# Attention over a masked image tower: TensorE's outer loop written out, local probabilities in a tile of their own, turned maxima copied by two engines

## The chip, the cores and the metric

The kernel runs on one core of a Trainium2 chip. The metric is the device time of one execution in microseconds (us), the median of three runs. TensorE (PE) multiplies matrices, VectorE (DVE) and ScalarE (ACT) work element by element, GpSimd (POOL) copies here, SyncE (SP) issues the DMAs. Each engine takes its own instructions in order; semaphores tie them together.

## The reference, cut to what matters

A convolution stage gives 8 batches of 4096 tokens with 64 channels. Then comes attention with 8 heads of 8 channels, under a mask that lets a query see the keys within 16 positions and, further away, only the keys marked as rich in information. A mixture of experts follows.

```python
local = jnp.abs(pos[None, :] - pos[:, None]) < 16
mask = jnp.where(local[None, :, :] | high_info[:, None, :], 0.0, -1e10)
attn = jnp.einsum('bhid,bhjd->bhij', q, k) * scale + mask[:, None, :, :]
attn = jax.nn.softmax(attn, axis=-1)
out = jnp.einsum('bhij,bhjd->bhid', attn, v)
```

## The kernel before

Three parts run one after the other: convolution, norms and projections; `attend`; the router and the experts. The change touches `attend` alone.

The marked keys of a batch are packed together, so attention is computed over `n` blocks of 256 packed keys (`n` is read at run time, 4 or more) plus a band of local keys. The work is cut into **units**: one unit is 512 queries (a tile `T`, 8 to a batch) times one group `g` of four heads (two groups). There are 8 x 8 x 2 = 128 units. Each unit has two passes over the keys. The first finds the row maxima: PE multiplies into `ps_m`, DVE reduces (`maxima_block`, four to a block of 256 keys, and `maxima_windows` for the band). The second computes `exp(score - maximum)` and the sums: PE multiplies into `ps_s` (`score`), ACT takes the exponential into `probs` (`pair`), PE multiplies by the values into `ps_o` (`values`). The first pass of the next unit runs interleaved with the second pass of this one; `ahead` says that there is a next unit in the batch, `ahead2` that there is one after it.

The maxima reach the second pass as extra rows of the query tile `qe`: DVE splits them into three bf16 parts (`maxima_found`), PE turns them (`turn_maxima`) into rows 32 to 39 (head A) and 96 to 103 (head B) of one bank of `ps_s`, named `mt_b`, and they are copied from there into `qe` (`maxima_rows`). Each copy counts `s_row` up by one, and `local_first` on PE waits for two. It is then that the band's scores of the next unit are computed: a mask matmul into each bank (`local_mask`), then `local_scores`; ACT's `local` takes their exponentials, and PE's `local_values` multiplies them by the values `vl` much later. Before the change these exponentials go into the half `probs[0:96, 1]`, the tile that `values(1, ...)` of the unit before still reads.

The order on each engine is written out by hand. `schedule` runs, on each of PE, ACT, DVE and POOL, a loop over 8 batches; in each a `lead` (first pass of the batch's first unit, alone), a loop over 7 tiles with both groups in its body, and then the two units of the last tile. Inside a unit there is a further loop over key blocks. `Fori` is a loop at run time: a jump back, taken by the engine's sequencer.

Three semaphores matter: `s_pr` counts ACT's exponentials (banks free again), `s_pv` counts finished `values`, `s_mr` counts DVE's reductions.

Of the kernel before, what the change touches and what calls it, by code (L numbers as in the profile page):

```python
# [29 lines left out]
PRIME = 32  # L30


class Sems:
# [19 lines left out]
    def settle(self, eng):  # L53


        eng.sem_inc(self.passed, 1)  # L56
# [655 lines left out]
def attend(nc, d, keep):  # L712
    G, HG = 2, NH // 2
    Q = 512
    NQ = NTOK // Q
    UNITS = B * NQ * G
    QW, KW = 64, 96
# [3 lines left out]
    LOW, SPECIAL, TURNED, KR = 32, 16, 8, 64  # L721
# [6 lines left out]
    LOCAL_BANKS = [(2, 0), (1, 2)]  # L728
# [6 lines left out]
    with ExitStack() as ctx:  # L735
        sb = lambda n, s, t=FP32: ctx.enter_context(nc.sbuf_tensor("a_" + n, s, t))
        pb = lambda n, s, t=FP32: ctx.enter_context(nc.psum_tensor("a_" + n, s, t))
        sem = Sems(nc, ctx)
        settle = sem.settle
# [3 lines left out]
        qe = sb("qe", [128, G, 2, Q], BF16)  # L743
# [3 lines left out]
        ks = sb("ks", [128, 2, 2, CH], BF16)  # L747
        vs = sb("vs", [128, 2, HG * VW])
        probs = sb("probs", [128, 2, HG, Q])
        mx = sb("mx", [128, MAXIT + 1, HG * 4])  # L750
        nm = sb("nm", [128, 2, 2, 4])
        rest = sb("rest", [128, 2, 2, 4])
# [15 lines left out]
        ps_s = pb("ps_s", [128, 3, 512])  # L768
# [45 lines left out]
                self.eng.reg_add(self.reg_k, self.reg_k, self.n)  # L814
                self.eng.reg_add(self.reg_z, self.reg_z, self.n * 6)

        def schedule(eng, count, lead, unit):
            def one(T, g, ahead, ahead2):
                count.unit(T * G + g)
                unit(T, g, ahead, ahead2)  # L820
                count.unit_done(ahead, ahead2)

            with eng.Fori(0, B) as b:
                count.batch(b)
                lead(b)
                count.lead_done()
                with eng.Fori(0, NQ - 1) as q:
                    for g in range(G):
                        one(b * NQ + q, g, True, True)
                one(b * NQ + (NQ - 1), 0, True, False)  # L830
                one(b * NQ + (NQ - 1), 1, False, False)

# [125 lines left out]
        def _(pe):  # L958
# [109 lines left out]
            def unit(T, g, ahead, ahead2):  # L1068
# [4 lines left out]
                def local_values():  # L1073
                    pe.wait_ge(s_ot, PRIME + U + 1)
                    pe.wait_ge(s_vl, PRIME + (U + 1) * (16 * VL_DMAS))
                    pe.wait_ge(s_pr, pr + 4)
                    settle(pe)
                    for w in range(NW):
                        for h in range(HG):
                            last = mm(ps_o[32 * h:32 * h + VW, QW * w:QW * w + QW], vl[:, w, VW * h:VW * h + VW],  # L1080
                                      probs[0:KW, 1, h, QW * w:QW * w + QW], start=(w == 0), stop=False,
                                      skip_group_check=True)
                    last.then_inc(s_pvl, 1)

# [161 lines left out]
            for h in range(HG):  # L1246
                last = mm(ps_o[32 * h:32 * h + 32, :], part128[:, :], ot[:, :], start=True, stop=True)
            last.then_inc(s_o0, 1)
            schedule(pe, count, lead, unit)
            e = pe.snap(count.reg_e)  # L1250
            pe.wait_ge(s_ot, PRIME + UNITS + 1)
            pe.wait_ge(s_mr, e + (PRIME - 1))
# [9 lines left out]
        @block.scalar  # L1262
        def _(act):
            count = Count(act)

            def sums_out(U, pv):
                act.wait_ge(s_on, PRIME + U)
                act.wait_ge(s_pv, pv)
                settle(act)
                nc.scalar.copy(ot[:, :], ps_o[:, :]).then_inc(s_ot, 1)  # L1270

            def turned_out(T):
                act.wait_ge(s_ont, PRIME + T + 1)
                act.wait_ge(s_fin, PRIME + T)
                settle(act)
                nc.scalar.copy(ont[:, :], ps_m[0:D, 1, 0, :]).then_inc(s_onc, 1)

            def maxima_rows(U, g):
                act.wait_ge(s_mt, PRIME + U + 1)
                settle(act)  # L1280
                for hh in range(2):
                    r = slice(64 * hh + LOW, 64 * hh + LOW + TURNED)
                    nc.scalar.copy(qe[r, g, :, :].rearrange("p j n -> p (j n)"), mt_b[r, :]).then_inc(s_row, 1)  # L1283

            def lead(b):
                maxima_rows(b * (NQ * G), 0)

            def unit(T, g, ahead, ahead2):
                U = T * G + g
                n, pr, pv = count.n, count.pr, count.pv  # L1290

                def local(jj):
                    act.wait_ge(s_sc, pr + (2 * jj + 2))
                    settle(act)
                    if jj == 1:
                        act.sem_inc(s_loc, 1)
                    for hh in range(2):
                        nc.scalar.activation(probs[0:KW, 1, 2 * jj + hh, :], ps_s[0:KW, LOCAL_BANKS[jj][hh], :],  # L1298
                                             ACT.Exp).then_inc(s_pr, 1)

                def pair(it, p, banks):
                    c, jj = p // 2, p % 2
                    if jj == 0:
                        act.wait_ge(s_pv, pv + it * 2 + (c - 1))
                        if c == 1:
                            act.wait_ge(s_pvl, PRIME + U + 1)
                    for hh in range(2):
                        act.wait_ge(s_sc, pr + it * 8 + (2 * p + hh + 5))
                        settle(act)
                        nc.scalar.activation(probs[:, c, 2 * jj + hh, :], ps_s[:, banks[hh], :],  # L1310
                                             ACT.Exp).then_inc(s_pr, 1)

                act.wait_ge(s_pv, pv)
                local(0)
                sums_out(U, pv)
                local(1)
                for p in range(4):
                    pair(0, p, PAIR_BANKS[p])
                for p in range(2):
                    pair(1, p, PAIR_BANKS[p])  # L1320
                if g == 0:
                    turned_out(T)
                for p in range(2, 4):
                    pair(1, p, PAIR_BANKS[p])
                with act.Fori(2, n - 1) as it:
                    for p in range(4):
                        pair(it, p, PAIR_BANKS[p])
                end = n - 1
                for p in range(2):
                    pair(end, p, PAIR_BANKS[p])  # L1330
                pair(end, 2, END_BANKS[2])
                if ahead:
                    maxima_rows(U + 1, 1 - g)
                pair(end, 3, END_BANKS[3])

            act.wait_ge(s_o0, PRIME + 1)
            schedule(act, count, lead, unit)
            k = act.snap(count.reg_k)
            sums_out(UNITS, act.snap(k * 2 + PRIME))
            turned_out(B * NQ)  # L1340

        @block.vector
        def _(dve):
# [11 lines left out]
            def maxima_windows(e, j):  # L1355
                dve.wait_ge(s_mx, e + (PRIME + j + 1))
                settle(dve)
                v.tensor_reduce(mx[:, 0, :].rearrange("p (hh j s) -> p hh j s", hh=2, j=2)[:, :, j, :],  # L1358
                                ps_m[:, j, :, 0:4 * KW].rearrange("p hh (s n) -> p hh s n", s=4), AX.X, ALU.max
                                ).then_inc(s_mr, 1)  # L1360

            def maxima_block(e, it, m, slot, entries=1):
                dve.wait_ge(s_mx, e + (PRIME + 1))
                settle(dve)
                out = mx[:, ds(it + 1, 1), :].rearrange("p a (hh c) -> p (a hh) c", hh=2)[:, :, 2 * m:2 * m + 2]
                v.tensor_reduce(out, ps_m[:, slot, :, :].rearrange("p hh (i n) -> p hh i n", i=2), AX.X, ALU.max  # L1366
                                ).then_inc(s_mr, entries)

            def maxima_found(U):
# [11 lines left out]
                dve.wait_ge(s_mch, PRIME + U * 3 + 3)  # L1381
                v.tensor_tensor(part(2), rest[:, :, :, :], part(1), ALU.subtract).then_inc(s_mts, 1)

            def lead(b):
                n, e = count.n, count.e
                v.memset(mx[:, :, :], -3.0e38).then_inc(s_mlm, 1)
                dve.wait_ge(s_mlm, PRIME + b + 2)
                settle(dve)
                for j in range(2):
                    maxima_windows(e, j)  # L1390
                with dve.Fori(0, n) as it:
                    for m in range(4):
                        maxima_block(e + (it * 4 + (2 + m)), it, m, m % 2)
                dve.wait_ge(s_mr, e + (n * 4 + (2 + PRIME)))
                settle(dve)
                maxima_found(b * (NQ * G))
                for j in range(2):
                    maxima_windows(e + (n * 4 + 2), j)
                for m in range(4):
                    maxima_block(e + (n * 4 + (4 + m)), 0, m, m % 2)  # L1400

# [20 lines left out]
            def unit(T, g, ahead, ahead2):  # L1422
# [29 lines left out]
                if ahead2:  # L1452
                    for j in range(2):
                        maxima_windows(e + (n * 4 - 2), j)
                    for m in range(4):
                        maxima_block(e + (n * 4 + m), 0, m, m % 2)

            schedule(dve, count, lead, unit)
# [546 lines left out]
```

## Time and profile before

| | |
|---|---|
| median of 3 runs | 7639.18 us (7633.58 to 7642.79) |
| the profiled execution: its time, its span | 7631.2 us, 7629.5 us |
| `attend`, from its first unit to its last | 1447 to 6729 us |
| PE / DVE / ACT / POOL busy over the span | 78% / 64% / 56% / 28% |
| mean granted TensorE clock | 0.816 of full |

The profile page cuts the span in 40 slices and shows each engine's busy share in each, then the costliest groups of instructions with their mean time and the idle time before them. Its chain of work that ended last covers only the experts' part here, so for `attend` the timelines of single engines and the list of waits have to be read.

### The profile page before, as it was taken

To read this page: it belongs to the slowest core of one execution; us is meant where nothing else is said; L and a number is where in the kernel's file an instruction comes from. 1 tells how busy PE (TensorE), PEld (TensorE's weight loads), DVE (VectorE), ACT (ScalarE), POOL (GpSimd) and SP (SyncE) were. 2 spreads that over 40 slices of the span, in tenths; PEclk is the share of its full clock that TensorE was granted. 3 is DMA by queue.
4 is the path that set the end of the run, shared out by engine and by line. 5 is a ranking of instruction groups with operands and counts; after the bars stand their busy time and mean duration, and the time that the engine had idled before them with its cause. 6 is when DMAs were issued, how large, how long until landed. Compare 5 with 4: busy or idle time off the path is not lost. (4 is left out here: it accounts for less than half of the span.)

```text
span 7629.5 us, 216339 instructions
## 1 busy us (share of the span) xinstructions
PE 5920.2 (78%) x65070; PEld 2773.6 (36%) x65071; DVE 4847.6 (64%) x5231; ACT 4282.4 (56%) x7527; POOL 2130.2 (28%) x5154
## 2 busy tenths in 40 slices
PE   1321979488788888888888888888788888864997
PEld 1221657233333333333333333333333333332554
DVE  5565434477677767775775776777677577744554
ACT  0000545366577767775775676667577766742443
POOL 0002740122222222222222222222222222202888
PEclk6655555688789989898998898889899888976999
DMA  4531977311010101001110110111101011110000
GB/s 82 100 60 39 264 177 162 66 24 25 20 34 20 24 18 32 22 21 32 25 24 21 37 24 21 35 25 24 31 20 24 20 23 24 23 47 12 28 27 28
DMA packets 673628, 335.85 MB, mean 44 GB/s; under 512 B 536840, under 2 KB 611656, under 8 KB 672456
## 3 DMA queue, kind: packets, MB, share of 16 engines
q1 hardware_dynamic: 598984, 300.70, 17.7%
q10 hardware_dynamic: 65792, 16.78, 1.1%
q8 instruction: 556, 9.11, 0.5%
q0 software_dynamic: 8192, 8.40, 0.4%
q14 instruction: 104, 0.85, 0.0%
HBM read 186.35 MB, written 136.85 MB: 42 GB/s over the span
## 5 line engine op out<-in xcount | busy, mean ns | idle before, releaser
L1366 DVE TENSOR_REDUCE a_mx<-a_ps_m 128x1024 f32 (+1 forms) x2752 | 3229.6, 1220 | 1180.6 <-PE a_ps_m L984 1109.2
L1310 ACT ACTIVATE a_probs<-a_ps_s 128x512 f32<-128x512 f32 x5504 | 2972.1, 595 | 870.3 <-PE a_ps_s L1087 800.5
L1093 PE MATMUL a_ps_o<-a_probs,a_vs 128*9 128x256 f32 x22016 | 1778.1, 392 | 11.5 <-ACT a_probs L1310 10.7
L1087 PE MATMUL a_ps_s<-a_qe,a_ks 64*128 64x512 bf16 x5504 | 1312.7, 414 | 201.7 <-ACT a_probs L1298 122.1
L984 PE MATMUL a_ps_m<-a_km,a_qm 64*128 64x256 bf16 x11008 | 1271.4, 299 | 130.9 <-DVE a_mx L1366 92.2
L1497 POOL COPY a_ks<-a_kc 128x256 bf16 x1376 | 550.7, 400 | 2207.4 <-PE a_ps_s L1087 1340.7
L1491 POOL COPY a_km<-a_kc 128x256 bf16 x1392 | 557.0, 400 | 1454.8 <-PE a_ps_m L984 1179.8
L1087 PEld LDWEIGHTS a_ps_s<-a_qe,a_ks 64*128 64x128 bf16 x5504 | 354.5, 95 | 1350.0 <-issue 1014.1
L984 PEld LDWEIGHTS a_ps_m<-a_km,a_qm 64*128 64x128 bf16 x11008 | 549.2, 98 | 535.8 <-issue 356.1
L1093 PEld LDWEIGHTS a_ps_o<-a_probs,a_vs 128*9 128x9 f32 x22016 | 355.2, 89 | 545.4 <-issue 396.2
L1298 ACT ACTIVATE a_probs<-a_ps_s 96x512 f32<-96x512 f32 x512 | 275.8, 588 | 486.2 <-PE a_ps_o L1093 313.1
L1004 PE MATMUL a_ps_s<-a_band_k,a_identb 128*96 128x512 bf16 x512 | 221.8, 446 | 360.2 <-ACT a_qe L1283 136.8
L219 PE MATMUL df<-xn_all,shift 128*128 x128 | 63.4, 659 | 473.2 <-DVE xn_all L294 473.2
L1503 POOL COPY a_vs<-a_vc 128x36 f32 x1376 | 292.8, 213 | 405.8 <-PE a_ps_o L1093 393.9
L1358 DVE TENSOR_REDUCE a_mx<-a_ps_m 128x8 f32<-128x768 f32 x256 | 234.0, 953 | 210.4 <-PE a_ps_m L973 206.9
L1865 DVE TENSOR_TENSOR f_mix<-f_op,rw 128x384 f32<-128x384 f32 x256 | 141.5, 553 | 308.2 <-PE f_op L1947 306.0
L705 DVE TENSOR_TENSOR rest<-qk,part 128x512 f32<-128x512 f32 x128 | 88.7, 693 | 379.8 <-ACT part L652 379.8
L1920 ACT ACTIVATE f_a<-f_up,f_b 128x512 f32<-128x512 f32 x192 | 131.9, 687 | 302.9 <-PE f_up L1939 302.9
L685 PEld LDWEIGHTS vp<-wv,xt 65*128 65x128 f32 x1024 | 250.0, 334 | 132.3 <-issue 132.3
L628 POOL DMA_INDIRECT tokc_dram<-xn_all,pos x256 | 256.2, 1001 | 115.2 <-issue 115.2
L1891 POOL TENSOR_TENSOR f_tmp<-f_b,rw 128x384 f32<-128x384 f32 x256 | 204.1, 828 | 257.5 <-DMA f_b<-in_expert_b 257.5
L1283 ACT COPY a_qe<-a_ps_s 8x1024 bf16<-8x1024 bf16 x256 | 256.8, 1003 | 24.5 <-PE a_ps_s L999 12.2
(240 smaller groups left out, 6007.3 us busy)
## 6 DMA issues: line engine op xcount, KB each, us to landing
op_dram<-part SPq DMA_DIRECT2D x224, 256.0 KB
v_dram<-vt SPq DMA_DIRECT2D x64, 288.0 KB, 5.1
a_kl<-op_dram SPq DMA_DIRECT2D x256, 68.0 KB
op_dram<-part SPq DMA_DIRECT2D x32, 512.0 KB
a_qm<-op_dram SPq DMA_DIRECT2D x256, 64.0 KB, 1.9
a_qe<-op_dram SPq DMA_DIRECT2D x256, 64.0 KB, 1.9
xs<-in_x SPq DMA_DIRECT2D x16, 1008.0 KB
a_vl<-v_dram SPq DMA_DIRECT2D x128, 72.0 KB, 2.6
```

The source lines that it names most:

```text
L628: pool.indirect_dma_start(out=d["tokc_dram"], out_offset=bass.IndirectOffsetOnAxis(ap=pos[:, k:k + 1], axis=0), in_=xn_all[:, p, C + c * W ...
L685: last = nc.tensor.matmul(vp[:, c, VW * q:VW * q + VW], xt[:, c, 128 * q:128 * q + 128], wv[:, :, :].rearrange("c h e -> c (h e)"), start= ...
L984: last = mm(ps_m[:, slot, hh, ITER * i:ITER * i + ITER], qm[half(hh), g, j, 128 * sub:128 * sub + 128], km[half(hh), j, :], start=True, st ...
L1087: mm(ps_s[:, (banks or PAIR_BANKS)[p][hh], :], ks[half(hh), c, jj, :], qe[half(hh), g, jj, :], start=True, stop=True).then_inc(s_sc, 1)
L1093: last = mm(ps_o[32 * h:32 * h + VW, n0:n0 + Q // 2], vs[:, c, VW * h:VW * h + VW], probs[:, c, h, n0:n0 + Q // 2], start=False, stop=end, ...
L1283: nc.scalar.copy(qe[r, g, :, :].rearrange("p j n -> p (j n)"), mt_b[r, :]).then_inc(s_row, 1)
L1298: nc.scalar.activation(probs[0:KW, 1, 2 * jj + hh, :], ps_s[0:KW, LOCAL_BANKS[jj][hh], :], ACT.Exp).then_inc(s_pr, 1)
L1310: nc.scalar.activation(probs[:, c, 2 * jj + hh, :], ps_s[:, banks[hh], :], ACT.Exp).then_inc(s_pr, 1)
L1366: v.tensor_reduce(out, ps_m[:, slot, :, :].rearrange("p hh (i n) -> p hh i n", i=2), AX.X, ALU.max).then_inc(s_mr, entries)
L1491: g_.tensor_copy(km[:, j, :], kc[:, ds(count.b % 2, 1), 2 * g + j, ds(at * ITER, ITER)].rearrange("p a n -> p (a n)")).then_inc(s_stage, 1)
L1497: g_.tensor_copy(ks[:, c, :, :], kc[:, ds(count.b % 2, 1), 2 * g:2 * g + 2, ds(it * ITER + CH * c, CH)] .rearrange("p a j n -> p (a j) n") ...
L1503: g_.tensor_copy(vs[:, c, :], vc[:, ds((count.b % 2) * NCH + it * 2 + c, 1), HG * VW * g:HG * VW * (g + 1)].rearrange("p a v -> p (a v)")) ...
```

## The change

There are three edits.

- `schedule` gets a flag `straight`. PE passes it: its loop over the seven tiles of a batch is written out as 14 units in a row. The loop over batches and the loops over key blocks stay. ACT, DVE and POOL keep all their loops.
- The local exponentials go to a tile of their own, `probs_l`. ACT therefore waits, ahead of `local(0)`, for the `local_values` of the unit before (`s_pvl`) in place of the last `values` of the unit before (`s_pv`); the wait for `s_pvl` in `pair` is gone. `sums_out` keeps its wait for `s_pv`.
- `maxima_rows` on ACT copies head A's rows alone; DVE copies head B's, in `lead` after the two windows, in a unit after the first block of the pass after next.

```diff
+        probs_l = sb("probs_l", [KW, HG, Q])
...
-                with eng.Fori(0, NQ - 1) as q:
-                    for g in range(G):
-                        one(b * NQ + q, g, True, True)
+                if straight:
+                    for q in range(NQ - 1):
+                        for g in range(G):
+                            one(b * NQ + q, g, True, True)
+                else:
+                    with eng.Fori(0, NQ - 1) as q:
+                        for g in range(G):
+                            one(b * NQ + q, g, True, True)
...
-            schedule(pe, count, lead, unit)
+            schedule(pe, count, lead, unit, straight=True)
...
             def maxima_rows(U, g):
                 act.wait_ge(s_mt, PRIME + U + 1)
                 settle(act)
-                for hh in range(2):
-                    r = slice(64 * hh + LOW, 64 * hh + LOW + TURNED)
-                    nc.scalar.copy(qe[r, g, :, :].rearrange("p j n -> p (j n)"), mt_b[r, :]).then_inc(s_row, 1)
+                r = slice(LOW, LOW + TURNED)
+                nc.scalar.copy(qe[r, g, :, :].rearrange("p j n -> p (j n)"), mt_b[r, :]).then_inc(s_row, 1)
...
                     for hh in range(2):
-                        nc.scalar.activation(probs[0:KW, 1, 2 * jj + hh, :], ps_s[0:KW, LOCAL_BANKS[jj][hh], :],
+                        nc.scalar.activation(probs_l[:, 2 * jj + hh, :], ps_s[0:KW, LOCAL_BANKS[jj][hh], :],
                                              ACT.Exp).then_inc(s_pr, 1)
...
-                        if c == 1:
-                            act.wait_ge(s_pvl, PRIME + U + 1)
...
-                act.wait_ge(s_pv, pv)
+                act.wait_ge(s_pvl, PRIME + U)
                 local(0)
                 sums_out(U, pv)
                 local(1)
...
+            def maxima_rows(U, g):
+                dve.wait_ge(s_mt, PRIME + U + 1)
+                settle(dve)
+                r = slice(64 + LOW, 64 + LOW + TURNED)
+                v.tensor_copy(qe[r, g, :, :].rearrange("p j n -> p (j n)"), mt_b[r, :]).then_inc(s_row, 1)
...
                 if ahead2:
                     for j in range(2):
                         maxima_windows(e + (n * 4 - 2), j)
-                    for m in range(4):
+                    maxima_block(e + n * 4, 0, 0, 0)
+                if ahead:
+                    maxima_rows(U + 1, 1 - g)
+                if ahead2:
+                    for m in range(1, 4):
                         maxima_block(e + (n * 4 + m), 0, m, m % 2)
```

DVE, the end of a unit, before: two windows (L1358), then the four reductions of the first key block of the pass after next (L1366), and the loop's jump.

```order
L1356 ISA
L1358 TENSOR_REDUCE a_mx<-a_ps_m 128x2x4
L1356 REGISTER_ALU
L1358 TENSOR_REDUCE a_mx<-a_ps_m 128x2x4
L1363 ISA
L1366 TENSOR_REDUCE a_mx<-a_ps_m 128x2x2
L1363 ISA
L1366 TENSOR_REDUCE a_mx<-a_ps_m 128x2x2
L1363 ISA
L1366 TENSOR_REDUCE a_mx<-a_ps_m 128x2x2
```

The same place on DVE after the change (lines have moved by three: L1361 are the windows, L1369 the blocks, L1391 the copy).

```order
L1359 ISA
L1361 TENSOR_REDUCE a_mx<-a_ps_m 128x2x4
L1359 REGISTER_ALU
L1361 TENSOR_REDUCE a_mx<-a_ps_m 128x2x4
L1366 ISA
L1369 TENSOR_REDUCE a_mx<-a_ps_m 128x2x2
L1391 COPY a_qe<-a_ps_s 8x1024
L1366 ISA
L1369 TENSOR_REDUCE a_mx<-a_ps_m 128x2x2
L1366 ISA
L1369 TENSOR_REDUCE a_mx<-a_ps_m 128x2x2
```

The copy stands between the first and the second of the four reductions; two more follow it.

PE, the turn from the second unit of the loop's body back to the first, before: the last maxima block and `values`, the jump of `schedule` (L827). The rows behind it belong to the unit that follows the loop; the jump itself goes back to its like at the loop's head.

```order
L1093 MATMUL a_ps_o<-a_probs,a_vs 9x256 x4
L1239 REGISTER_ALU
L984 MATMUL a_ps_m<-a_km,a_qm 128x256 x4
L1093 MATMUL a_ps_o<-a_probs,a_vs 9x256 x4
L813 ISA
L827 COMPARE_AND_BRANCH
L802 ISA
L1004 MATMUL a_ps_s<-a_band_k,a_identb 96x512
L1154 ISA
```

The same turn on PE after the change (L1010 is the mask, L1099 `values`, L990 the maxima).

```order
L1099 MATMUL a_ps_o<-a_probs,a_vs 9x256 x4
L1245 REGISTER_ALU
L990 MATMUL a_ps_m<-a_km,a_qm 128x256 x4
L1099 MATMUL a_ps_o<-a_probs,a_vs 9x256 x4
L814 ISA
L1010 MATMUL a_ps_s<-a_band_k,a_identb 96x512
L1160 ISA
L1010 MATMUL a_ps_s<-a_band_k,a_identb 96x512
L1016 MATMUL a_ps_s<-a_qe,a_kl 96x64 x16
```

The jump is gone and the next unit's mask follows directly. On ACT the order of the work stays as it was, with one copy in place of two and other waits.

## Rows read from the trace of the kernel before

**Rows 1.** The page: the span, and one group of POOL

```profile
span 7629.5 us, 216339 instructions
...
L1497 POOL COPY a_ks<-a_kc 128x256 bf16 x1376 | 550.7, 400 | 2207.4 <-PE a_ps_s L1087 1340.7
```

**Rows 2.** Busy time by stretch: the units of `attend`, first to last

```profile
core 0: us, PE busy (x) PEld busy (x) DVE busy (x) ACT busy (x) POOL busy (x), PEclk, DMA share, GB/s
1447.00:6729.00 5282.00, 4531.73 (x59112) 1883.41 (x59112) 3699.89 (x3949) 3607.03 (x6473) 1287.67 (x4131) 0.88 0.12 25
```

**Rows 3.** Timeline of PE, turn from group 0 to 1: start, length, work, idle

```profile
3018.24 0.39 PE L1004 MATMUL a_ps_s<-a_band_k,a_identb 128*96 128x512 bf16 x1 [1.10 <-ACT a_qe L1283]
...
3020.75 0.62 PE L1093 MATMUL a_ps_o<-a_probs,a_vs 128*9 128x256 f32 x8
...
3022.75 0.55 PE L1010 MATMUL a_ps_s<-a_qe,a_kl 64*96 64x64 bf16 x16
3024.23 0.39 PE L1087 MATMUL a_ps_s<-a_qe,a_ks 64*128 64x512 bf16 x2 [0.93 <-ACT a_probs L1298]
```

**Rows 4.** Timeline of ACT, the same turn, with a stretch of steady work ahead

```profile
3004.30 4.51 ACT L1310 ACTIVATE a_probs<-a_ps_s 128x512 f32<-128x512 f32 x8 [0.20 <-PE a_ps_s L1087]
...
3016.07 2.03 ACT L1283 COPY a_qe<-a_ps_s 8x1024 bf16<-8x1024 bf16 x2
3018.12 1.09 ACT L1310 ACTIVATE a_probs<-a_ps_s 128x512 f32<-128x512 f32 x2
3021.70 1.08 ACT L1298 ACTIVATE a_probs<-a_ps_s 96x512 f32<-96x512 f32 x2 [2.49 <-PE a_ps_o L1093]
3022.67 0.58 ACT L1270 COPY a_ot<-a_ps_o 128x512 f32<-128x512 f32 x1
3023.49 1.08 ACT L1298 ACTIVATE a_probs<-a_ps_s 96x512 f32<-96x512 f32 x2 [0.24 <-PE a_ps_s L1010]
```

**Rows 5.** Timeline of DVE, the same turn

```profile
2998.82 12.90 DVE L1366 TENSOR_REDUCE a_mx<-a_ps_m 128x1024 f32 x11
...
3015.25 1.21 DVE L1366 TENSOR_REDUCE a_mx<-a_ps_m 128x4 f32<-128x1024 f32 x1
3016.86 2.36 DVE L1366 TENSOR_REDUCE a_mx<-a_ps_m 128x4 f32<-128x1024 f32 x2 [0.40 <-PE a_ps_m L984]
3020.97 1.23 DVE L1366 TENSOR_REDUCE a_mx<-a_ps_m 128x4 f32<-128x1024 f32 x1 [1.76 <-PE a_ps_m L984]
```

**Rows 6.** Timeline of PE, turn to the next tile, where the loop jumps back

```profile
3061.07 0.62 PE L1093 MATMUL a_ps_o<-a_probs,a_vs 128*9 128x256 f32 x8
3064.42 1.08 PE L1004 MATMUL a_ps_s<-a_band_k,a_identb 128*96 128x512 bf16 x2 [2.73 <-issue]
```

**Rows 7.** The list of waits: who for whom, us in total, times, longest

```profile
ACT a_probs L1298 <- PE a_ps_o L1093: 313.1, 120, 3.9
PE a_ps_s L1004 <- issue: 132.7, 48, 3.3
```

**Rows 8.** Busy time by stretch: units with the jump, then without (n = 6)

```profile
sum 264.33, PE 230.98 PEld 95.87 DVE 191.93 ACT 186.93 POOL 66.92; mean PE 38.50 PEld 15.98 DVE 31.99 ACT 31.15 POOL 11.15
...
2937.21:2979.39 42.18, 38.15 (x499) 16.32 (x498) 32.05 (x34) 30.58 (x56) 11.17 (x36) 0.88 0.11 25
3022.67:3063.09 40.42, 35.67 (x499) 15.35 (x498) 32.06 (x34) 30.57 (x56) 11.17 (x36) 0.96 0.11 26
sum 247.75, PE 222.05 PEld 94.76 DVE 192.33 ACT 183.48 POOL 67.02; mean PE 37.01 PEld 15.79 DVE 32.05 ACT 30.58 POOL 11.17
```

**Rows 9.** The same for a batch with n = 5: sums of six units each

```profile
sum 231.86, PE 198.68 PEld 84.31 DVE 163.66 ACT 161.22 POOL 55.81; mean PE 33.11 PEld 14.05 DVE 27.28 ACT 26.87 POOL 9.30
...
sum 220.94, PE 195.79 PEld 82.68 DVE 164.83 ACT 157.43 POOL 55.81; mean PE 32.63 PEld 13.78 DVE 27.47 ACT 26.24 POOL 9.30
```

**Rows 10.** Groups of DVE instructions by shape: busy us, mean ns

```profile
L1644 DVE COPY r_logits<-r_lg 128x192 f32 x8 | 2.8, 351 | 0.0
L707 DVE CAST part<-rest 128x512 bf16<-128x512 f32 x128 | 54.8, 428 | 4.4
```

**Rows 11.** Timeline of DVE in a `lead`

```profile
2089.21 4.62 DVE L1366 TENSOR_REDUCE a_mx<-a_ps_m 128x4 f32<-128x1024 f32 x4 [0.16 <-PE a_ps_m L984]
```

More of the change, by code:

```diff
@@ L815, in unit_done, with schedule @@
                 self.eng.reg_add(self.reg_z, self.reg_z, self.n * 6)
-        def schedule(eng, count, lead, unit):
+        def schedule(eng, count, lead, unit, straight=False):
             def one(T, g, ahead, ahead2):
@@ L1080, in local_values @@
                             last = mm(ps_o[32 * h:32 * h + VW, QW * w:QW * w + QW], vl[:, w, VW * h:VW * h + VW],
-                                      probs[0:KW, 1, h, QW * w:QW * w + QW], start=(w == 0), stop=False,
+                                      probs_l[:, h, QW * w:QW * w + QW], start=(w == 0), stop=False,
                                       skip_group_check=True)
@@ L1398, in lead @@
                     maxima_windows(e + (n * 4 + 2), j)
+                maxima_rows(b * (NQ * G), 0)
                 for m in range(4):
```

## The prediction

> **What bounds the kernel now.** The first view is the busy time by stretch, for where the time lies. `attend` runs its 128 units from 1447 to 6729 us, 5282 of the span's 7629.5 us, and no engine is busy throughout: PE 86%, DVE 70%, ACT 68% [rows 1, 2]. The number of key blocks comes from the page: POOL makes two `ks` copies to a block and unit, 1376 in all, so n is 1376/2/128 = 5.4 on average [rows 1].
>
> The second view is the timeline of ACT and of DVE inside a unit. In the middle of a unit both are full: ACT runs eight exponentials in 4.51 us and idles 0.20, so 4.71 us to a key block, and DVE runs eleven reductions in 12.90 us without a pause, 1.17 us each, 4.69 to a block [rows 4, 5]. Nothing in the change makes either of them faster there. What is left is the turn between units: a unit with n = 6 lasts 247.75/6 = 41.3 us [rows 8], of which six blocks explain 28.3.
>
> The third view is the timeline of PE, ACT and DVE through one such turn, to be read side by side. ACT copies the two sets of turned maxima one after the other, 3016.07 to 3018.10 [rows 4]. PE waits for the second and starts the band's mask at 3018.24, after 1.10 us of idling [rows 3]. ACT is through with its last `pair` at 3019.21 and then idles 2.49 us, until `values` of the old unit is done, since the local exponentials overwrite what it reads [rows 4]. Their input has long been there by then. They start at 3021.70, so PE's second local scores come at 3022.75, and the first `score` of the new unit at 3024.23 [rows 3]. From this `score` on the unit runs its fixed course. DVE meanwhile idles 0.40 and 1.76 us [rows 5].
>
> The fourth view is the list of waits, which says how often this is so. ACT's wait for `values` ahead of the local exponentials occurs 120 times, once at each turn within a batch [rows 7]. PE idles ahead of the mask for nothing that the profile shows 48 times, 132.7 us, 2.76 each [rows 7]. The loop over seven tiles jumps back six times in each of 8 batches, 48 times, and the timeline shows the gap exactly there: `values` ends at 3061.69, the next mask starts at 3064.42 [rows 6]. The jump is all that stands there. The Trainium skill (Runtime: NRT & Kernel Launch, Instruction fetch mechanics) says that a taken branch to code outside a small sequential window stalls until it is fetched. By that rule, the trace agrees.
>
> So there are 64 turns from group 0 to 1, 48 turns with the jump, 8 turns from the loop into the last tile, and 8 leads.
>
> **The change, part by part.** I take the turn of the timelines and lay it out again under the new waits. Latencies from an engine's end to the next one's start are kept as shown: 0.14 us from the copy to the mask, 0.33 from `values` to ACT (3021.37 to 3021.70), 0.19 from the local scores to ACT (3023.30 to 3023.49) [rows 3, 4].
>
> *The copies.* ACT's is one: 3016.07 to 3017.09. DVE's starts when its first block ends at 3016.46 [rows 5]. The trace has no such copy. The nearest rows are a copy of 192 f32 elements out of PSUM in 351 ns [rows 10] and the reductions of 1024 elements out of PSUM in 1.17 to 1.21 us [rows 5]: together 0.86 us for 832 elements, so 1.21 us at 1024 is what a copy at that slope takes, the upper bound. The lower bound is the cast to bf16 of 512 elements in 428 ns [rows 10]; twice the elements at that rate are 0.86 us. I take 1.2, because the source is PSUM as in the first two. The copy then ends at 3017.7 and the mask starts at 3017.8, 0.4 earlier than now. The Trainium skill (VectorE: DVE Perf Modes, The perf-mode tier table) allows a copy out of PSUM at most twice the plain rate, an estimate of 0.66 us by its cost table. By that rule the mask starts with ACT's copy at 3017.2.
>
> It hardly matters which: the second mask also needs the first exponential of ACT's last `pair`, which now starts at 3017.15 and gives it at 3017.75. So the local scores start at 3018.3 either way, 1.1 us earlier than the 3019.4 of now.
>
> *The wait.* `values` follows, 3018.8 and 3019.65 to 3020.3 (PE keeps its own spacing). ACT's local exponentials no longer wait for it: they start at 3018.85 + 0.19 = 3019.05 and end at 3020.1. `sums_out` does wait, 3020.6 to 3021.2. PE's second local scores need only the first of those exponentials, so they follow `values` directly, 3020.7 to 3021.3 where they are now at 3022.75 to 3023.30. ACT's second pair starts at 3021.5, its first exponential ends at 3022.06, and `score` starts at 3022.2. That is 2.0 us earlier than 3024.23. Of this 2.0, ACT bounds the start and the end, PE the middle. DVE bounds none of it.
>
> *What queues behind DVE's copy.* The second, third and fourth blocks. The second ends at 3018.95 instead of 3018.05; PE wants its slot at 3019.3, so 0.2 us are left after the latency. The fourth ends at 3021.4, and DVE's next input comes no earlier than 3022.9. The copy costs nothing in a unit. If that cover were gone it would cost 1.2 us.
>
> *The lead* has no such cover. There DVE runs the four blocks end to end, 4.62 us [rows 11], and PE's last maxima block waits for the second. The copy stands ahead of all four. 8 x 1.2 = 9 us are lost. (With the page's 0.66 it would be 5.)
>
> *The jump.* The excess of a unit that contains it over one that doesn't, in the same batch, is what it costs with all that follows: 231.86/6 - 220.94/6 = 1.8 us with n = 5 [rows 9], 264.33/6 - 247.75/6 = 2.8 us with n = 6 [rows 8]. That brackets the raw gap of 2.76. I take 2.4, as more batches have n = 5 than 6, and the spread includes a slower clock. The 2.0 of the waits comes on top, since both kinds of turn have the wait for `values`.
>
> *The clock.* Two n = 6 units without the jump last 42.18 us at a mean clock of 0.88 and 40.42 at 0.96 [rows 8]. With two levels, 1.2 and 2.4 GHz, a mean of 0.88 is 10 us at the lower one, 0.96 is 3 us, and the difference is worth 1.76 us. PE has idled in the turn before it falls; a turn with less idling should keep it high more often. How often cannot be read here. I take the bounds nothing and 120 x 1.8 = 211 us, and choose a value near the lower, 14 us: that the 21 n = 6 turns without a jump all get the shorter time (41.1 to 40.4).
>
> **The sum.**
> - 64 x 2.0 = 128
> - 48 x (2.0 + 2.4) = 211
> - 8 x 2.0 = 16
> - leads: -9
> - clock: 14
>
> Together 360 us less. From the profiled execution's own 7631.2 that gives 7271. The median of the runs shown is 8 us above it, so 7279, and I say 7280.
>
> **The rivals.**
> - *The clock gives much more.* PE's idling in a turn is about halved, and with the jump cut by more. If the low stretch mostly goes, half or more of the 211 us come on top: 7279 - 14 - 140 = about 7125 to 7180. For it: PE is at the higher level through the full middle of a unit, and falls after a turn. Against: both values, 0.88 and 0.96, occur behind the same turn.
> - *Another engine's jump takes the place of PE's.* ACT, DVE and POOL jump back at the same 48 turns. ACT's jump lies in the 2.4 us of idling, and only 0.85 us of it remain. If it takes as long as that idling lets it, (2.4 - 0.85) x 48 = 74 us come back: 7355. Against: by the program's order ACT's loop body has a seventh of PE's instructions.
> - *DVE is the bound, and its copy counts in full.* It is as full as ACT in the middle of a unit. 128 x 1.2 = 154 us less the 9 already counted: 7425. Against: DVE idles 2 us in the turn [rows 5].
> - *Slower: the long straight code can't be fetched in time.* The loops over key blocks stay, and each now stands at 14 places instead of 2. If the jump back in them stalled like the outer one, 2.76 us for each of n - 4 = 1.4 jumps in 112 units would be 433 us, so 7280 + 433 = 7713. It decides from 83% of these jumps on. Against: ACT's steady 4.71 us to a block shows no stall at these jumps now [rows 4], and the distance that they jump is the same. By the same page of the Trainium skill straight code is fetched ahead and the fetch hidden; no run here shows that for this length.
> - *No gain at all:* the new waits are as late as the old ones. The rows leave no room for it.
>
> **How the numbers follow.** The forecast (7200 to 7340) has 0.6, the clock 0.19, another engine's jump 0.09, DVE 0.07, slower 0.03, no change 0.02. The range that holds 8 in 10 takes the first three, with most of each: 7160 to 7370. Within 0.2%, 15 us, a measurement of this kernel cannot tell a change from none. Faster is then 0.95, same 0.02, slower 0.03.
>
> **What would show it.** In the profile after: ACT's idle time ahead of the local exponentials falls from 2.49 to about 0.8 us, with the local scores as releaser and no longer `values`. The 48 idle times for nothing ahead of the mask are gone. A DVE copy of 8x1024 takes 0.7 to 1.2 us, 128 times; ACT's copies halve to 128. A unit with n = 6 lasts 38.4 to 39.3 us in both groups. I am wrong if DVE idles less than its copy is long, if ACT or DVE shows a new idle time at the loop's turn, if PE's gaps appear inside the units, or if PE's mean clock in `attend` moves far from its 0.88 [rows 2].

## The result: 7639 to 7056 us, and the profile after

The changed kernel takes 7056.02 us (median of 4 runs, 7051.65 to 7069.37) against 7636.38 us of the kernel before beside it: a ratio of 0.9242, 95% interval 0.9226 to 0.9258. That is 580 us less where 360 were forecast, and outside the range of 7160 to 7370. The direction was right, the size was not.

First the turn on ACT and DVE that [rows 4] and [rows 5] show for the kernel before, in the same columns. Lines have moved: L1288 and L1391 are the two copies, L1303 the local exponentials, L1276 `sums_out`, L1313 `pair`, L1369 DVE's blocks.

```profile
2808.71 1.00 ACT L1288 COPY a_qe<-a_ps_s 8x1024 bf16<-8x1024 bf16 x1
2809.74 1.08 ACT L1313 ACTIVATE a_probs<-a_ps_s 128x512 f32<-128x512 f32 x2
2811.48 1.08 ACT L1303 ACTIVATE a_probs_l<-a_ps_s 96x512 f32<-96x512 f32 x2 [0.65 <-PE a_ps_s L1016]
2812.92 0.59 ACT L1276 COPY a_ot<-a_ps_o 128x512 f32<-128x512 f32 x1 [0.37 <-PE a_ps_o L1099]
2814.01 1.08 ACT L1303 ACTIVATE a_probs_l<-a_ps_s 96x512 f32<-96x512 f32 x2 [0.50 <-PE a_ps_s L1016]
```

```profile
2807.93 1.21 DVE L1369 TENSOR_REDUCE a_mx<-a_ps_m 128x4 f32<-128x1024 f32 x1
2809.17 0.70 DVE L1391 COPY a_qe<-a_ps_s 8x1024 bf16<-8x1024 bf16 x1
2809.90 3.70 DVE L1369 TENSOR_REDUCE a_mx<-a_ps_m 128x4 f32<-128x1024 f32 x3
2815.54 2.57 DVE L1369 TENSOR_REDUCE a_mx<-a_ps_m 128x4 f32<-128x1024 f32 x2 [1.94 <-PE a_ps_m L990]
```

ACT idles 0.65 us ahead of the local exponentials instead of 2.49, and its releaser is now the local scores. The two copies end at 2809.71 (ACT) and 2809.87 (DVE). DVE's takes 0.70 us and leaves 1.94 us of idling before the next unit's first block.

PE in the same turn, to be read against [rows 3] (L1010 mask, L1016 local scores, L1093 `score`, L1086 `local_values`).

```profile
2810.01 0.86 PE L1010 MATMUL a_ps_s<-a_band_k,a_identb 128*96 128x512 bf16 x2 [0.23 <-DVE a_qe L1391]
...
2813.26 0.55 PE L1016 MATMUL a_ps_s<-a_qe,a_kl 64*96 64x64 bf16 x16
2814.75 0.39 PE L1093 MATMUL a_ps_s<-a_qe,a_ks 64*128 64x512 bf16 x2 [0.94 <-ACT a_probs_l L1303]
...
2816.69 1.08 PE L1086 MATMUL a_ps_o<-a_probs_l,a_vl 96*9 96x64 f32 x64
```

From the start of ACT's copy to the first `score` it is 2814.75 - 2808.71 = 6.04 us; before it was 3024.23 - 3016.07 = 8.16. So this turn is 2.1 us shorter, as forecast. The last row shows what was not forecast: the 64 products of `local_values` take 1.08 us. The kernel before, behind its turn, needs 1.90 us for the same:

```profile
3026.04 1.90 PE L1080 MATMUL a_ps_o<-a_probs,a_vl 96*9 96x64 f32 x64
```

It is the same work at another clock: the granted clock over these products is 1.00 here and 0.50 in the kernel before. Busy time by stretch shows the same on a larger scale: `attend` as a whole first (against 0.88 in [rows 2]), then two successive units with n = 6 (the kernel before has 0.96 and 0.88 in [rows 8]). The granted clock PEclk is the third number from the right.

```profile
1447.00:6170.00 4723.00, 4239.78 (x59082) 1774.07 (x59082) 3781.93 (x4076) 3483.23 (x6345) 1288.91 (x4131) 0.95 0.13 28
...
2700.44:2737.44 37.00, 34.55 (x501) 14.87 (x500) 32.63 (x36) 29.61 (x54) 11.17 (x36) 1.00 0.52 88
2737.44:2775.90 38.46, 35.74 (x497) 15.15 (x496) 32.66 (x35) 30.16 (x56) 11.15 (x36) 0.96 0.09 20
```

At 0.96 the unit takes 38.46 us, 2.0 less than the 40.42 of before at the same 0.96 [rows 8]. The other unit never falls below 2.4 GHz and takes 37.00. Its shorter time is a second gain, 1.46 us, on top of the turn's.

The page's group of ACT's local exponentials (its last parts are the idle time ahead of them and what ended most of it), and then the list of waits of PE (sum in us, count, longest in us), to be held against [rows 7]:

```profile
L1303 ACT ACTIVATE a_probs_l<-a_ps_s 96x512 f32<-96x512 f32 x512 | 275.8, 588 | 176.3 <-PE a_ps_s L1016 176.3
```

```profile
PE a_ps_m L975 <- issue: 29.5, 7, 4.5
PE a_ps_s L1010 <- DVE a_qe L1391: 25.6, 112, 0.2
```

The turn comes as often as before, but PE waits 25.6 us in all for DVE's copy, in 112 cases, and the row of 132.7 us for nothing ahead of the mask is gone. The batch's own jump, seven times, is still there.

### The profile page after: what moved, and what is told of

It reads as the page before. It is cut to its first block and busy times, and to the rows that moved or that the text cites. A ratio compares the mean times of both kernels' runs of the same rounds, so it can differ in the third digit from the quotient of the medians.

```text
span 7049.9 us, 215571 instructions
## 1 busy us (share of the span) xinstructions
PE 5628.2 (80%) x65070; PEld 2662.1 (38%) x65071; DVE 4934.6 (70%) x5359; ACT 4158.8 (59%) x7399; POOL 2129.7 (30%) x5154
## 5 line engine op out<-in xcount | busy, mean ns | idle before, releaser
L1369 DVE TENSOR_REDUCE a_mx<-a_ps_m 128x1024 f32 (+1 forms) x2752 | 3227.3, 1220 | 558.2 <-PE a_ps_m L990 482.6
L1313 ACT ACTIVATE a_probs<-a_ps_s 128x512 f32<-128x512 f32 x5504 | 2964.4, 596 | 699.6 <-PE a_ps_s L1093 669.8
L1099 PE MATMUL a_ps_o<-a_probs,a_vs 128*9 128x256 f32 x22016 | 1733.8, 384 | 11.5 <-ACT a_probs L1313 10.7
L1093 PE MATMUL a_ps_s<-a_qe,a_ks 64*128 64x512 bf16 x5504 | 1231.6, 391 | 226.0 <-ACT a_probs_l L1303 120.3
L990 PE MATMUL a_ps_m<-a_km,a_qm 64*128 64x256 bf16 x11008 | 1189.1, 284 | 135.6 <-DVE a_mx L1369 97.1
L1093 PEld LDWEIGHTS a_ps_s<-a_qe,a_ks 64*128 64x128 bf16 x5504 | 353.1, 94 | 1313.3 <-issue 981.9
L990 PEld LDWEIGHTS a_ps_m<-a_km,a_qm 64*128 64x128 bf16 x11008 | 522.2, 95 | 505.2 <-issue 339.7
L1099 PEld LDWEIGHTS a_ps_o<-a_probs,a_vs 128*9 128x9 f32 x22016 | 354.3, 89 | 522.2 <-issue 372.4
L1361 DVE TENSOR_REDUCE a_mx<-a_ps_m 128x8 f32<-128x768 f32 x256 | 234.0, 953 | 210.7 <-PE a_ps_m L979 207.2
L1303 ACT ACTIVATE a_probs_l<-a_ps_s 96x512 f32<-96x512 f32 x512 | 275.8, 588 | 176.3 <-PE a_ps_s L1016 176.3
L1961 PE MATMUL f_op<-f_w,f_a 128*128 128x128 f32 x1536 | 218.7, 287 | 49.8 <-DVE f_mix L1879 41.2
L170 ACT ACTIVATE prod<-xn_all 128x4096 f32 x4 | 14.5, 3616 | 406.3 <-issue 406.3
```

The costliest lines, as they stand in the source:

```text
L990: last = mm(ps_m[:, slot, hh, ITER * i:ITER * i + ITER], qm[half(hh), g, j, 128 * sub:128 * sub + 128], km[half(hh), j, :], start=True, st ...
L1093: mm(ps_s[:, (banks or PAIR_BANKS)[p][hh], :], ks[half(hh), c, jj, :], qe[half(hh), g, jj, :], start=True, stop=True).then_inc(s_sc, 1)
L1099: last = mm(ps_o[32 * h:32 * h + VW, n0:n0 + Q // 2], vs[:, c, VW * h:VW * h + VW], probs[:, c, h, n0:n0 + Q // 2], start=False, stop=end, ...
L1303: nc.scalar.activation(probs_l[:, 2 * jj + hh, :], ps_s[0:KW, LOCAL_BANKS[jj][hh], :], ACT.Exp).then_inc(s_pr, 1)
```

## Experiments

Two tables carry the argument; the runs follow. Times are medians; the ratio is to the kernel before beside each, which took 7631 to 7641 us in the different sets, so times from different sets can be off against each other by some 9 us. The time at 1.2 GHz is the sum of the trace's records of that granted clock between the first and the last unit of `attend`. A unit is measured from one `ot` copy of ACT to the next; there are 112 that are neither the first of a batch nor span a `lead`, and one counts as wholly at 2.4 GHz when no record at 1.2 GHz touches it.

| kernel | us | ratio, 95% interval | at 1.2 GHz, us | units wholly at 2.4 GHz, of 112 |
|---|---|---|---|---|
| before | 7638 | 1 | 1249 | 0 |
| waits alone | 7543 | 0.9881 (0.9864 to 0.9897) | 1082 | 12 |
| split alone | 7458 | 0.9763 (0.9747 to 0.9779) | 1072 | 13 |
| straight alone | 7445 | 0.9745 (0.9729 to 0.9761) | 973 | 11 |
| waits + split | 7349 | 0.9626 (0.9610 to 0.9643) | 894 | 17 |
| straight + split | 7300 | 0.9554 (0.9533 to 0.9575) | 894 | 15 |
| straight + waits | 7219 | 0.9455 (0.9439 to 0.9470) | 683 | 47 |
| all three (the change) | 7056 | 0.9242 (0.9226 to 0.9258) | 485 | 77 |
| before, filled | 7538 | 0.9879 (0.9863 to 0.9896) | 703 | 64 |
| straight, filled | 7223 | 0.9455 (0.9440 to 0.9469) | 290 | 112 |
| the change, filled | 6996 | 0.9161 (0.9148 to 0.9173) | 345 | 112 |
| the same, leads too | 6983 | 0.9145 (0.9133 to 0.9158) | 140 | 112 |

Mean time of a unit of group 1 that stays at 2.4 GHz throughout:

| us | straight | waits | split | waits + split | the change |
|---|---|---|---|---|---|
| n = 6 | 39.00 | 38.18 | 37.94 | 36.99 | 37.03 |
| n = 5 | 34.44 (filled) | 33.59 | 33.40 | 32.42 | 32.44 |

### Each part alone

Straight alone is the kernel before with `straight=True` on PE:

```diff
-            schedule(pe, count, lead, unit)
+            schedule(pe, count, lead, unit, straight=True)
```

> The kernel before with TensorE's tile loop written out, and nothing else. Theory A (the gain beyond the forecast is TensorE's clock, which stays high once the turns idle less in all): only the 48 jump gaps go, about 48 x 2.4 = 115 us less, ratio 0.985; the turns still wait for ScalarE, so units with n = 5 still lose about 7 us to the lower level and a unit without the jump still lasts 36.8 us. Theory B (written-out code makes the units themselves faster): 335 us less, ratio 0.956, and units with n = 5 last about 34.5 us.

Measured: 193 us less (7638.42 to 7445.17), between the two theories. Units with n = 5 of group 1 went from a mean of 36.8 to 36.35 us, not to 34.5, so theory B's uniform gain is not there; but the jump costs 4.0 us, not 2.4. Of it, the unit with the jump shows 2.8 us (n = 5) and 4.0 (n = 6), and the unit behind it another 0.4 and 0.8. And units appear that were absent before. Here is one at 0.96, as slow as the one of before, and one that never falls:

```profile
2797.18:2837.76 40.58, 36.33 (x501) 14.95 (x500) 32.15 (x34) 30.58 (x56) 11.21 (x36) 0.96 0.39 80
2837.76:2876.67 38.91, 34.56 (x497) 14.59 (x496) 32.05 (x33) 31.05 (x57) 11.18 (x36) 1.00 0.09 20
```

Waits alone has `probs_l` and its waits, the loop and both copies on ACT as before:

```diff
-                act.wait_ge(s_pv, pv)
+                act.wait_ge(s_pvl, PRIME + U)
                 local(0)
```

> The kernel before with the local probabilities in a tile of their own and the waits that go with it; loop and copies as before. By the timeline the first score of a unit comes 0.95 us earlier at the 72 turns without the jump, and no earlier at the 48 with it, where the jump hides ScalarE's wait: 68 us less, ratio 0.991. Theory A: some clock on top, up to 60 us. Theory B: nothing on top.

Measured: 95 us less, of which 27 are on top of the 68 expected from the turns. A unit at the full clock is 0.8 to 0.9 us shorter than in straight.

Split alone has DVE's copy and nothing else of the change:

```diff
-                for hh in range(2):
-                    r = slice(64 * hh + LOW, 64 * hh + LOW + TURNED)
-                    nc.scalar.copy(qe[r, g, :, :].rearrange("p j n -> p (j n)"), mt_b[r, :]).then_inc(s_row, 1)
+                r = slice(LOW, LOW + TURNED)
+                nc.scalar.copy(qe[r, g, :, :].rearrange("p j n -> p (j n)"), mt_b[r, :]).then_inc(s_row, 1)
...
+                if ahead:
+                    maxima_rows(U + 1, 1 - g)
```

> The kernel before with the two copies of the turned maxima side by side on ScalarE and VectorE, nothing else. By the timeline the whole turn moves 1.1 us earlier at all 120 turns, less about 6 us for the leads: 126 us less, ratio 0.984. Theory A: some clock on top, since 1 us of idling goes from each turn. Theory B: nothing on top. If VectorE were the bound (a rival of the prediction) it would gain less than 60 us.

Measured: 181 us less, of which 55 are on top of the 126 expected from the turns. VectorE is not the bound. A unit at the full clock is 1.0 to 1.1 us shorter.

### Both edits of the turn, and the jump on top

Waits + split is the changed kernel with PE's loop back.

> The changed kernel with TensorE's loop back in its place. Turns: 72 x 2.0 + 48 x 1.1 = 197 us, less 6 for the leads: 190 us less, ratio 0.975. Theory A: the turns with the jump still idle for 3 us and pull the clock down behind them, the 72 others stay high and bring up to 72 x 1.8 = 130 us more (ratio 0.958). Theory B: ratio 0.975.

Measured: 289 us less, 0.9626, near theory A. At the full clock the unit takes 36.99 us, no more than in the change: the turn is whole without the written-out loop. But only 17 units get there. The list of waits shows the jumps:

```profile
PE a_ps_s L1010 <- issue: 136.8, 48, 3.6
```

Busy time by stretch shows a unit without the jump, and the one behind it with it:

```profile
2777.27:2815.73 38.46, 35.98 (x500) 15.30 (x498) 32.75 (x36) 29.69 (x54) 11.17 (x36) 0.96 0.43 85
2815.73:2858.92 43.19, 38.36 (x497) 16.27 (x498) 32.70 (x35) 30.15 (x55) 11.15 (x36) 0.88 0.09 18
```

The unit with the jump is at 0.88 and 4.7 us longer. Removing the jumps from this kernel is worth 7349 - 7056 = 293 us, 6.1 each. The same edit on the kernel before is worth 4.0 each.

Straight + waits and straight + split are the changed kernel less one of the other two edits.

> The changed kernel without the split of the copies. Turn: 0.95 us earlier than in straight (7445 us) at all 120 turns, 114 us. Theory A: idling falls too, so some of the 140 stretches at the lower clock outside the leads go as well, 20 to 80 us more: 7250 to 7310, ratio 0.949 to 0.957; an undisturbed unit with n = 5 takes 33.5 us. Theory B: 7331, ratio 0.960.

Measured: 7219 us, beyond the range of theory A (7250 to 7310). Undisturbed units 33.6 us against the 33.5 expected.

> The changed kernel with the local probabilities back in the shared tile. Turn: 1.1 us earlier than in straight at all 120 turns, 132 us less 6 for the leads. Theory A: 20 to 80 us more from the clock: 7240 to 7300, ratio 0.948 to 0.956; an undisturbed unit with n = 5 takes 33.4 us. Theory B: 7319, ratio 0.958.

Measured: 7300 us, the end of the range. One edit brings 226 us on top of straight and the other 145, although split shortens the turn by more. The difference is in the table: 47 units at the full clock against 15. (The profiled run of straight + waits is the slowest of its four, 7248 us, so its count may be low.) The amount of idling does not explain this. The list of waits shows what PE still idles ahead of its masks, in straight + waits (first line) and in straight + split (the other two):

```profile
PE a_ps_s L1010 <- ACT a_qe L1289: 137.5, 120, 1.7
PE a_ps_s L1009 <- DVE a_qe L1392: 25.6, 112, 0.2
PE a_ps_s L1009 <- ACT a_probs L1302: 93.7, 128, 0.8
```

The waits edit leaves the 1.1 us ahead of the first mask and takes away the 0.7 us between the two masks; split does the reverse. The 0.9 us ahead of the first `score` stay in both. So the kernel that idles more in its turn keeps the full clock more often, and the length of the idling alone does not decide it. Where it lies may; what it is about the place, no run here shows.

### Filling PE's idle times

The idling and the clock were only found together so far. To tell whether the one causes the other, the idling has to go while every wait stays. These kernels put matrix products that nobody reads into PE's idle times: into a free part of a bank ahead of the wait, or the mask again. In front of the last group stands one more wait, for the exponential that frees its bank.

```diff
+                for _ in range(4):
+                    mm(ps_s[0:LOW, MT_BANK, :], identb[:, 0:LOW], band_k[:, :, :].rearrange("p a n -> p (a n)"),
+                       start=True, stop=True, skip_group_check=True)
                 pe.wait_ge(s_row, PRIME + (U + 1) * 2)
...
+                pe.wait_ge(s_pr, pr + 2)
+                settle(pe)
+                for _ in range(3):
+                    mm(ps_s[0:KW, 0, :], identb[:, 0:KW], band_k[:, :, :].rearrange("p a n -> p (a n)"),
+                       start=True, stop=True, skip_group_check=True)
                 pe.wait_ge(s_stage, z + (PRIME + 2))
```

> The written-out loop alone (7445 us), with matrix products that nobody reads put into TensorE's idle times of each turn: four ahead of the first mask, one and three between the masks, three ahead of the first score. Every wait on ScalarE stays. They leave the result as it is. Theory A (idling in the turn pulls the clock down, and one 3.4 us stretch at 1.2 GHz costs 1.0 to 1.4 us): most of the 140 stretches outside the leads go, 100 to 180 us less than straight, so 7270 to 7345 and a ratio to the kernel before of 0.952 to 0.962; an undisturbed unit with n = 6 takes 39.0 us as in straight. Theory B (the extra gain of the changed kernel has nothing to do with the idling): the same as straight or slower, ratio 0.9745 or above.

Measured: 7223 us, 223 less than straight, more than theory A expected and against theory B. The stretches show two units in a row, at 1.00, 38.94 and 39.06 us: the 39.0 of straight's few undisturbed units, now in all 112.

```profile
2784.53:2823.47 38.94, 37.16 (x508) 15.37 (x507) 32.08 (x33) 31.06 (x57) 11.16 (x36) 1.00 0.09 20
2823.47:2862.53 39.06, 37.41 (x512) 15.73 (x511) 32.00 (x34) 30.60 (x57) 11.19 (x36) 1.00 0.12 27
```

So idling in the turn is what pulls the clock down, and with the waits in place the clock alone is worth 223 us. PE does more work and the kernel is faster.

The same fillers on the kernel before, jumps included:

> The kernel before, loop and waits as they are, with the same unread products in the idle times of each turn as straight_fill. The 2.7 us gap of the jump can't be filled. If the gap costs its own length and one stretch at the lower clock behind it (2.8 + 1.2 us), the 48 jumps make it 190 us slower than straight_fill: 7415 us, ratio 0.970. If part of the gap is hidden behind ScalarE's waits, 7340 us, ratio 0.961. Units without the jump last 34.4 us with n = 5, as in straight_fill.

Measured: 7538 us, 93 less than the 7631 of the kernel before beside it, and slower than either forecast. Units without the jump take 34.43 us and stay at 2.4 GHz, as expected. Those with it take 40.6 on average, 6.2 more. The timeline of PE behind one of the jumps shows why:

```profile
3777.86 0.62 PE L1097 MATMUL a_ps_o<-a_probs,a_vs 128*9 128x256 f32 x8
3780.95 1.27 PE L1004 MATMUL a_ps_s<-a_band_k,a_identb 128*96 128x512 bf16 x5 [2.47 <-issue]
3782.16 0.41 PE L1010 MATMUL a_ps_s<-a_qe,a_kl 64*96 64x64 bf16 x10
3784.11 0.45 PE L1010 MATMUL a_ps_s<-a_qe,a_kl 64*96 64x64 bf16 x6 [1.54 <-issue]
```

There are two gaps for nothing, 2.47 us and 1.54 us, the second in the middle of a row of like products. The list of waits has the second kind 40 times, 43.7 us in all, 1.1 us on average:

```profile
PE a_ps_s L1010 <- issue: 43.7, 40, 1.7
```

In the kernel before this second gap has no row. PE waits there for ScalarE shortly behind the same products, 0.9 us ahead of the first `score`, which may hide it; that was not shown by itself.

The fillers on the changed kernel (three products ahead of the first `score`), and then also one product per block in the leads:

> The changed kernel with three unread products ahead of the first score, where TensorE idles 0.94 us. Theory A: the 35 or so stretches at the lower clock outside the leads mostly go, 20 to 45 us less than the changed kernel, ratio to the kernel before 0.918 to 0.921 against 0.924. Theory B: no gain.

> The same with one unread product per maxima block in the leads, where TensorE idles half the time at the lower clock. Theory A: the first unit of a batch, which now starts at the lower clock and takes 35.4 us with n = 5 against 32.4 for the others, loses most of that 3 us: a further 15 to 25 us less than after_fill. If the product is too long for the gap at the lower clock, the leads grow instead and nothing is gained.

Measured: 6996 and 6983 us, ratios 0.9161 and 0.9145 against the change's 0.9242. The first gains 60 us, more than expected, and no unit outside the leads falls any more. The second gains 13 us more, at the edge of what the two intervals tell apart; the first units of batches with n = 5 went from 35.4 to 32.6 us. It is the fastest version of the study.

### Room on DVE

A memset of a scratch tile right behind DVE's copy:

```diff
                 if ahead:
                     maxima_rows(U + 1, 1 - g)
+                    for _ in range(1):
+                        v.memset(scratch[:, :], 0.0)
```

> The changed kernel with a VectorE memset of about 0.95 us right behind its copy, in each of 120 units. My account: VectorE has 0.2 to 0.7 us of room before TensorE's next block waits for its slot, so 0.3 to 0.7 us per unit, 35 to 80 us more than the changed kernel (ratio 0.929 to 0.935). If VectorE bounds the unit as a whole (a rival of the prediction): 114 us more, ratio 0.939. If it has 2 us of room throughout: nothing.

Measured: 7151 us, 95 more than the change, ratio 0.9361 (0.9347 to 0.9376), just above my range. The timeline of DVE shows the 0.91 us, that of PE the wait it makes:

```profile
3353.96 0.70 DVE L1392 COPY a_qe<-a_ps_s 8x1024 bf16<-8x1024 bf16 x1
3354.94 0.91 DVE L1470 MEMSET a_scratch<- 128x1024 f32 x1 [0.28 <-PE a_ps_m L991]
```

```profile
3357.23 0.39 PE L991 MATMUL a_ps_m<-a_km,a_qm 64*128 64x256 bf16 x4 [0.51 <-DVE a_mx L1370]
```

Units at the full clock are 33.02 us instead of 32.44 (n = 5) and 37.59 instead of 37.03: 0.57 us, or 68 us over 120 turns. The other 27 us go with the clock: the time at 1.2 GHz rose from 485 to 573 us.

## Why the prediction was wrong

*The turn: right.* 2.0 us at equal clock was forecast, 2.12 is on the timeline, 2.0 between the undisturbed units (39.00 to 37.03, 34.44 to 32.44). Filled, where the clock plays no part, the two edits of the turn are worth 7223 - 6996 = 226 us; the terms for them were 128 + 96 + 16 - 9 = 231. The parts are right too: 0.95 and 1.1 us were expected ahead of the runs, 0.84 and 1.05 measured.

*The leads: right in kind.* DVE's copy delays its four blocks there; from the start of the last part of the maxima to the first mask it was 5.3 us and is 5.9, about 5 us over 8 leads where 9 were taken.

*The copy: mis-sized, without effect.* 0.696 us, all 128 alike, is below both the 1.2 that I took and my lower bound of 0.86, which was set from a cast of other types. The Trainium skill (VectorE: DVE Perf Modes, The perf-mode tier table) caps a copy out of PSUM at twice the plain rate, for which the prediction had an estimate of 0.66 us; by that rule, the trace agrees. That it had no effect is owed to the copy being short. The memset run shows the room behind it to be about 0.35 us (0.91 put in, 0.57 paid). A copy of 1.2 us, 0.5 longer, would have overrun it and cost some 0.15 us a unit, an estimate, where the prediction saw 0.2 us left over.

*The jump: the first step that failed.* "The excess of a unit that contains it over one that doesn't, in the same batch, is what it costs with all that follows": that took 2.4 us, and 4.0 were measured when the jump went alone. The neighbour used as the yardstick was itself behind a jump and paid for it with its clock: when the jump went, its time at 1.2 GHz fell from 6.8 to 5.2 us (n = 5) and from 5.9 to 3.4 us (n = 6), and it became 0.4 and 0.8 us shorter. That is missed twice, once as its own loss and once because it makes the yardstick too long. This is 193 us instead of 115.

*The clock: the step that failed most.* "I take the bounds nothing and 211 us, and choose a value near the lower, 14 us." With 226 for the turn and 193 for the jump, 580 - 226 - 193 = 161 us are left, and nothing in the turn's timeline holds them. The filled kernels give the same from the other side: straight had 223 us to gain by the clock and the changed kernel has 60, so 163 were taken. They lie in units that stay at 2.4 GHz to their end, 77 of 112 where there had been none. The bounds held the term; the choice inside them had no reason but that both clock values occurred behind the same kind of turn. That says nothing of a shorter turn; straight, without a jump, still has both 0.96 and 1.00 behind one kind of turn. Two signs that the prediction named came: the mean clock of `attend` went from 0.88 to 0.95, and units with n = 6 took 37.4 and 37.7 us on average in the two groups, not 38.4 to 39.3. The rival that named the clock was given 0.19, and a time of 7125 to 7180, still too slow. It priced the jump at 2.4, and its sum takes the 14 us off a second time where they had to be put back: with the whole of the 211 it would have been 7082.

*The other rivals.* No other engine's jump took the place of PE's: ACT idles 0.65 us ahead of its first local exponentials with PE as releaser. DVE does not bound the unit. The written-out code shows hardly a gap for nothing inside its units: three in the changed kernel, of 0.35 us at most and 0.7 in all, and seven of 3.9 us in all in straight + waits.

Together: 226 + 193 + 161 = 580, against 231 + 115 + 14 = 360.

## What to carry to other kernels

Where TensorE is near its full clock but falls behind short idle times, price an edit that removes idling twice: by the time it removes, and by the units that will then stay at 2.4 GHz. The second part is not additive, and the length of the idling that goes does not give it; here each of three edits alone brought 95 to 193 us, 469 together, and all three brought 580. A cheap test of how much there is to be had is to fill the idle times with unread products, with every wait left as it is. And a comparison of a unit with its neighbour prices a disturbance too low if the neighbour still feels it.

## What the runs showed of the hardware

- Short idle times of TensorE cost more than their length. With the same waits, filling them saved 223 us of 7445 and took the time at 1.2 GHz from 973 to 290 us. One unit in the changed kernel at a mean of 0.96 instead of 1.00 takes 38.46 us instead of 37.00.
- Which idle time goes can matter more than how much. Taking away 0.7 us between the masks left 47 of 112 units wholly at 2.4 GHz, taking away 1.1 us ahead of them 15, both with the loop written out. Why is open.
- The jump back of TensorE over two units left one gap in the kernel before, 2.8 us on average, and two in the filled one: 2.5 us, and 1.1 us more on average (40 times) some 10 products on. Its price went from 4.0 us in the kernel before to 6.1 us in the kernel with the shorter turn, and 6.6 in the filled one (7538 - 7223 over 48).
- Written out, 14 units in a row instead of two showed 0.7 us of gaps for nothing over all 8 batches in the changed kernel, where the jumps had 132.7. The Trainium skill (Runtime: NRT & Kernel Launch, Instruction fetch mechanics) says that sequential code is fetched ahead at a cost that is mostly hidden. By that rule, the trace agrees at this length.
- VectorE copies 1024 bf16 elements from PSUM to SBUF in 0.696 us. In the 120 turns ScalarE makes the same copy out of another part of the same bank, overlapping it in time, and takes 1.002 us, as without VectorE beside it (1.003).
